# Filler matmuls in the shared expert's and the router's waits, and the rank products after the shared transpose, in the first preparation of a two-layer MoE kernel

## What was changed

In `route` and `shared_out`, called from the first preparation with `fill=6`, TensorE issues six fp16 products of 128 x 128 by 128 columns whose result nobody reads, after it has waited for the bank to be free and ahead of its wait for ScalarE's copy. The order of a chunk becomes `shared_T`, `rank`, `shared_out` in place of `rank`, `shared_T`, `shared_out`. TensorE waits once at the start for the fp16 constants. The calls from the attention stage keep `fill=0`.

```diff
@@ -1351,9 +1351,17 @@
                                                 xn[n % 2][:, j, k * P:(k + 1) * P], ident[:, :])
                     i.then_inc(xT_in_psum, 1)
 
-            def route(n):
+
+            FILL = 6
+
+            def keep_busy(n, ps):
+                for _ in range(n):
+                    nc.tensor.matmul(ps[:, 0:P], ones16[:, :], iota_lo[:, :], start=True, stop=True)
+
+            def route(n, fill=0):
+                pe.wait_ge(lgs_ready, 2 * n)
+                keep_busy(fill, rs_ps[0])
                 pe.wait_ge(xT_ready, KH * (n + 1))
-                pe.wait_ge(lgs_ready, 2 * n)
                 for j in range(TT):
                     for k in range(KH):
                         i = nc.tensor.matmul(rs_ps[j // 2][:, (j % 2) * RS:(j % 2 + 1) * RS],
@@ -1388,24 +1396,26 @@
                     i = nc.tensor.transpose(sT_ps[n // NCH][0:I, j * P:(j + 1) * P], act_s[:, j, :], ident[:, :])
                 i.then_inc(sT_in_psum, 1)
 
-            def shared_out(n):
+            def shared_out(n, fill=0):
+                pe.wait_ge(x_shared, TT * n)
+                keep_busy(fill, sy_ps[0])
                 pe.wait_ge(sT_ready, n + 1)
-                pe.wait_ge(x_shared, TT * n)
                 for j in range(TT):
                     i = nc.tensor.matmul(sy_ps[j // 2][:, (j % 2) * H:(j % 2 + 1) * H],
                                          sT[0:I, j * P:(j + 1) * P], wsd[:, :], start=True, stop=True)
                 i.then_inc(s_down, 1)
 
             def prepare():
+                pe.wait_ge(consts16, 6)
                 transpose_x(0)
                 route(0)
                 for n in range(NCH):
                     if n + 1 < NCH:
                         transpose_x(n + 1)
-                        route(n + 1)
+                        route(n + 1, FILL)
+                    shared_T(n)
                     rank(n, n)
-                    shared_T(n)
-                    shared_out(n)
+                    shared_out(n, FILL)
 
             def positions(f):
                 pe.wait_ge(run_ready, f * NCH + CHUNKS[f])
```

## The program it belongs to

```python
x = x + 0.5 * ffn(layernorm(x))     # the change acts in this one
x = x + attn(layernorm(x))
x = x + 0.5 * ffn(layernorm(x))

def ffn(h):                          # 64 experts of width 64, top 8 of each token
    shared = jnp.dot(silu(h @ shared_gate_w.T) * (h @ shared_up_w.T), shared_down_w.T)
    shared = sigmoid(h @ shared_expert_gate_w.T) * shared
    probs = softmax(h @ router_w.T)
    top_vals, top_idx = lax.top_k(probs, 8)
    top_vals = top_vals / sum(top_vals)
    ...                              # each expert on its tokens, weighted by top_vals
    return expert_out + shared
```

## The kernel as it stood

| | value |
|---|---|
| time, median of 3 runs | 1893.96 us |
| profiled execution: its own time, span | 1899.7 us, 1898.0 us |
| mean granted TensorE clock | 0.891 |
| PE busy | 1538.1 us (81%) |
| DVE busy | 1085.0 us (57%) |
| ACT busy | 670.5 us (35%) |
| POOL busy | 1080.9 us (57%) |
| the first preparation's chunks in the span | about 12 to 134 us |

### Its profile

One profiled execution on the slowest core, in us unless ns is written; L12 is line 12 of the kernel. 1 busy time (PEld: TensorE's weight loads), 2 busy tenths in 40 slices (PEclk: granted clock), 3 DMA queues, 4 the chain that ended last, 5 costly groups with the idle time before them and its releaser, 6 DMA issues. The chain is left out here.

```text
span 1898.0 us, 31334 instructions
## 1 busy us (share of the span) xinstructions
PE 1538.1 (81%) x8322; PEld 1114.7 (59%) x8323; DVE 1085.0 (57%) x3306; ACT 670.5 (35%) x1328; POOL 1080.9 (57%) x1139
## 2 busy tenths in 40 slices
PE   5868699999999705777777856699999998998880
PEld 5653288888888503444444632288888886444440
DVE  5879734444444455668888749734444443566664
ACT  3319634444444202233333317634444443100000
POOL 2100177777777477777771000177777774777776
PEclk8769899999999857798888868899999999999995
DMA  8500066666666533333331084066666665333334
GB/s 296 142 12 1 20 183 206 205 205 202 204 208 203 170 97 100 90 104 109 107 107 39 23 274 95 23 187 208 199 205 206 208 203 174 115 116 116 116 116 127
DMA packets 148822, 271.45 MB, mean 143 GB/s; under 512 B 23303, under 2 KB 110282, under 8 KB 147405
## 3 DMA queue, kind: packets, MB, share of 16 engines
q0 software_dynamic: 52224, 142.68, 26.6%
q1 hardware_dynamic: 96524, 127.95, 21.1%
HBM read 178.13 MB, written 92.41 MB: 143 GB/s over the span
## 5 line engine op out<-in xcount | busy, mean ns | idle before, releaser
L524 POOL DMA_INDIRECT work<-xn_dram,idx x608 | 574.8, 945 | 547.7 <-DVE idx L1039 345.1
L538 POOL DMA_INDIRECT wd<-y_dram,pos_u x256 | 274.1, 1071 | 96.7 <-issue 64.6
L1479 PE MATMUL bank<-wd,work 64*128 x1216 | 303.3, 390 | 2.0 <-ACT work L630 1.8
L1460 PE MATMUL bank<-wgu,work 128*128 x2432 | 300.3, 278 | 2.2 <-DVE work L1045 1.9
L1460 PEld LDWEIGHTS bank<-wgu,work 128*128 128x128 f32 x2432 | 286.8, 194 | 3.6 <-issue 3.6
L538 POOL DMA_INDIRECT work<-y_dram,pos_u x224 | 213.5, 953 | 87.5 <-issue 54.5
L1052 DVE SCALAR_TENSOR_TENSOR work<-work,bank 128x256 f32<-128x256 f32 x152 | 64.0, 421 | 334.7 <-ACT work L625 334.7
L1479 PEld LDWEIGHTS bank<-wd,work 64*128 64x128 f32 x1216 | 215.8, 187 | 53.8 <-issue 27.5
L1441 PE MATMUL bank<-ident,work 128*128 128x128 f32 x1216 | 160.5, 276 | 21.9 <-DMA work<-xn_dram,idx 21.9
L1060 DVE COPY work<-bank 128x512 f32<-128x512 f32 x152 | 105.2, 692 | 127.0 <-PE bank L1479 127.0
L1093 DVE SCALAR_TENSOR_TENSOR x<-work,w,x 128x256 f32<-128x256 f32 x224 | 103.3, 482 | 104.1 <-DMA work<-y_dram,pos_u 103.8
(11 more groups left out here) (193 smaller groups left out, 1987.6 us busy)
## 6 DMA issues: line engine op xcount, KB each, us to landing
y_dram<-work SPq DMA_DIRECT2D x304, 256.0 KB, 2.6
wgu<-in_gate_up SPq DMA_DIRECT2D x8, 2048.0 KB, 10.5
work<-xn_dram,idx POOLq DMA_INDIRECT x608, 3.7
xn_dram<-work SPq DMA_DIRECT2D x16, 512.0 KB, 3.5
wd<-in_down SPq DMA_DIRECT2D x4, 2048.0 KB, 22.0
wd<-y_dram,pos_u POOLq DMA_INDIRECT x256, 2.8
result<-x SPq DMA_DIRECT2D x8, 512.0 KB, 3.4
wd<-in_down SPq DMA_DIRECT2D x1, 4080.0 KB, 37.2
```

The source lines that it names most:

```text
L524: nc.gpsimd.indirect_dma_start(out=xg[t % RING], out_offset=None, in_=xn_dram, in_offset=bass.IndirectOffsetOnAxis(ap=idx[:, t:t + 1], axis=0)
L538: nc.gpsimd.indirect_dma_start(out=yb[f][i % ring], out_offset=None, in_=y_dram, in_offset=bass.IndirectOffsetOnAxis(ap=pos_u[:, at_col:at ...
L1460: i = nc.tensor.matmul(gu_ps[par][:, t * P:(t + 1) * P], eT[par][:, k, t * P:(t + 1) * P], wgu4[:, k, bass.DynSlice(e, 2, step=2), :], sta ...
L1479: i = nc.tensor.matmul(y_ps[t // 2][:, (t % 2) * H:(t % 2 + 1) * H], aT[par][0:I, t * P:(t + 1) * P], wd4[0:I, :, bass.DynSlice(e, 2, step ...
```

## Forecast, written ahead of the run

VectorE was taken to set the pace, TensorE only where late with the ranks. Terms of 1.3, 6 and about 4 us make 11; 1 to 1.5 return, about +9.5 us: 1903.5 us, range 1898.5 to 1908.

## Timing with the edit

Run time went up by 0.63%.

The changed kernel takes 1907.32 us, the median of 5 runs (1906.25 to 1910.59), beside 1895.62 us of the kernel before (5 runs, 1892.93 to 1898.58). The ratio is 1.0063 with a 95% interval of 1.0047 to 1.0079: 11.7 us slower. The profiled execution took 1910.59 us, with a span of 1908.9 us.

A forecast was written before the change was run, and what follows sets the result against it.

The forecast's parts named there:

- First read of the ranks: Start of the reads of the ranks, chunk 0: comes 1.3 us later, its ranks being short.
- Six chunks of 15.6 us in place of 14.65: The chunks between the first read of the ranks and the last chunk: the longer chunks add 6 us.
- The last chunk: Last chunk of the first preparation, which had no wait for the ranks before: adds about 4 us.
- 1 to 1.5 us back behind the last ranks: After the last ranks: 1 to 1.5 us return, as the transpose is no longer in the way.
- the ranks ran under VectorE's router weights: Old order: ranks ran beside VectorE's router weights; in the full-clock chunk VectorE read them without a wait.
- The high clock will be rare: TensorE's clock in the new order: rarely high, as TensorE stands idle in each chunk; about 16 us a chunk when low.
- The fillers fit into short waits and cost nearly nothing: In front of the router: six small products fit into waits of about 0.7 to 1.1 us, nearly free.
- The forecast's strongest way to a smaller time: Clock high throughout, last shared product 2 us instead of 3.8, chunks 15.2: about 4.5 us added, 1898.5 us.

## Afterwards

### Why the forecast time held, and which of its steps did not

The main cause of the measured outcome is the order of TensorE's work. VectorE is the engine that a chunk of the first preparation runs on (11.3 us of work in each of chunks 1 to 5; the chunks are numbered 0 to 7). Before, the rank products stood ahead of the shared transpose. In chunks 0, 3 and 7 they were done when VectorE came to read them; in the five others VectorE waited 2.8 to 3.9 us, because TensorE, at a mean clock of about 0.65, was still in the router's product when VectorE's gate was done. Placed after the shared transpose, which needs that gate, the ranks can start only when VectorE has nothing left to do ahead of reading them, so it stands idle in every chunk: 30.5 us in place of 16.9. Of these 13.6 us, 10.1 come in the three chunks that had no wait.

The two parts do not add. The order alone took 1904.75 us, 8.0 more than the 1896.76 us of the kernel before, and the fillers alone 1887.11 us, 9.7 less; together they would give 1.7 us less, and the whole change gives 11.7 us more. The fillers get TensorE to the ranks earlier, which is a gain only while nothing else holds the ranks back, and the new order makes them wait for the gate.

- The forecast was 1903.5 us, and 1907.32 us were measured, 11.7 us more than before where 9.5 were forecast.
- First read of the ranks, forecast 1.3 us later: it came 1.2 us later (28.85 to 30.06 us). This held.
- Six chunks of 15.6 us in place of 14.65: they took 93.03 us, 15.5 each, where the kernel before took 87.97, 14.66 each. That is 5.1 us against a forecast of 6, and held. In detail they were 17.3, 15.7, 15.2, 15.7, 15.2 and 14.0 us, so the mean hid two misses against the forecast's own figures: the chunk with its ranks at the low clock took 17.3 us where 16 were forecast, and the last of the six, which has less work for VectorE, took 14.0. That they cancelled was luck.
- The last chunk, forecast about 4 us longer: it took 15.56 us in place of 9.95, which is 5.6 us. This term was sized too small. The ranks were priced at 2.96 us, from a row where the clock was back at the high level. In chunks 1 and 7 TensorE had stood idle for 4.9 and 5.9 us, worked at clock 0.50 when it went on, and VectorE waited 5.53 us in place of about 3.5. With 44 more products in place of the idle time of chunk 7, behind the same work at the same low clock, the clock came back, VectorE waited 3.92 us, and the last chunk took 13.95 us, which is the 4 us longer of the forecast. In the median the kernel with those products in chunks 1 and 7 gained nothing (1908.91 us); in its trace chunk 2 then had the long wait and lost 1.4 us.
- 1 to 1.5 us back behind the last ranks, where the transpose no longer stands: 1.34 us (7.27 us before, 5.93 after). This held. The four terms as measured, 1.2, 5.1, 5.6 and -1.3, make the 10.5 us by which the positions start later in the trace.
- Before, the ranks ran under VectorE's router weights: true of chunks 0, 3 and 7 only. In the slow chunks they began after the gate (at 83.00 us in chunk 4, the gate at 82.32), which is why the new order adds only 3.5 us of waiting in these five.
- The high clock will be rare, as TensorE stands idle in each chunk: this failed. The mean clock of the first six chunks after the first read was 0.71 to 0.82, above the 0.65 of a slow chunk before; without the fillers it was 0.60 to 0.66 in the same order. It cost the sum little, for in the new order the chunk hangs on the chain of gate, transpose and ranks, and in five of the six chunks most of the ranks ran at the high clock.
- The fillers fit into short waits and cost nearly nothing: true as far as it went, but the step missed what they bring. In the old order they alone made the kernel 9.7 us faster (0.9949, interval 0.9933 to 0.9965), with the clock of most chunks at 0.74 in place of 0.65 and the router's product at 2.9 to 3.7 us in place of 4.4 to 5.5. The forecast's strongest way to a smaller time named the clock, but with only 5 us less and with the new order in place; from the forecast's own terms, with chunks of 15.2 us, about 5.5 us would be added there (1.3, 3.3 and 4, less 1.25 and 1.8) and not the 4.5 that it gave. So the forecast sum was close, in part by luck, since the fillers' gain does not show behind the new order: without them it took 1904.75 us and with them 1907.32, with intervals of the ratios that overlap.

The Trainium skill, "TensorE: Matmul & The Clock Gate", section "What's actually happening", says that TensorE's array has two clock levels, 2.4 GHz when it is busy and 1.2 GHz once it has been idle. The traces agree with the two levels: the ranks of chunk 1 ran at 0.50 behind an idle stretch of 4.9 us, and those of chunk 6 at 1.00 behind one of 0.86 us. They also show the low level without a long idle stretch: behind those 0.86 us TensorE worked without a gap from 119.7 to 123.1 us at 1.00, and the work from 123.1 us on, still without a gap, ran at 0.50.

What stays open: the two places of the fillers were not tried one by one, so it is not shown which of them holds the clock up in the old order; in the trace the clock is higher behind those ahead of the router's product (0.93 in place of 0.50 at its start in chunk 1), and stays low behind those ahead of the shared product. The fillers' code also exchanges two waits of TensorE at each of these places, and all kernels here but the one before have that; it was not tried alone. The time of the fillers alone was compared through one trace and five runs; that the clock is the cause of its gain rests on the windows and durations of that trace, not on a run that changes the clock by other means. Why the clock falls in the middle of TensorE's work is open. Moving VectorE's slot weights ahead of its read of the ranks took the time to 1900.19 us, and not all the way, because VectorE then waited 9.7 us for the shared product, which TensorE also makes after the ranks.

### What to carry to other kernels

Before a piece of work is put behind another, look at what the engine that sets the pace does in the meantime: in a full-clock chunk, ranks that ran beside VectorE's work cost nothing, and 3.5 us of stillness once they stood behind VectorE's last step. Try the two halves of such a change apart, since one part here was worth 9.7 us and the other took about 20 away. Price work that follows a long wait of TensorE at the low clock: here the ranks then took 4.5 us and not 2.9.

### What the runs showed of the hardware beyond that

- With twelve small fp16 products in a chunk, in waits of about 0.7 us each, the mean granted clock of a slow chunk was 0.74 in place of about 0.65, and the kernel was 9.7 us faster, though TensorE was already busy for 13.3 to 14.7 us of a 14.7 to 16.1 us chunk.
- In the run with the long waits filled TensorE stood idle for 4.92 us with the clock still granted in full (1.00 in the window 52 to 57 us), and the work after it ran at 0.51: the loss shows in the work behind the wait, not in the wait. In chunk 7 the clock was at 0.50 before the wait, stayed there through 5.91 us of idle time, and came back where 44 products filled it.
- The rank products, in part fp32 (0.43 us a pair at the high clock, 0.69 us at the low one), take 2.9 us at the high clock and 4.5 us at the low one, until VectorE reads them: a factor of 1.6, not two.
